# Layer 1 to layer 2 of a graph network: the step between them moved into the pipeline of the small networks

**Trace summary.** One profiled execution on the slowest core, in us unless ns is written; L12 is line 12 of the kernel. 1 busy time (PEld: TensorE's weight loads), 2 busy tenths in 40 slices (PEclk: granted clock), 3 DMA queues, 4 the chain that ended last, 5 costly groups with the idle time before them and its releaser, 6 DMA issues. The chain is left out here.

```text
span 9287.7 us, 75104 instructions
## 1 busy us (share of the span) xinstructions
PE 2007.5 (22%) x10154; PEld 1160.3 (12%) x10154; DVE 6317.5 (68%) x29224; ACT 2573.6 (28%) x7534; POOL 6683.8 (72%) x6679
## 2 busy tenths in 40 slices
PE   7599978640000000002344400000000000000000
PEld 4255534320000000001222200000000000000000
DVE  9799989842774444444777778989877898962222
ACT  0011111101220022222444445555432455530000
POOL 7777777777767777777776604777777777777777
PEclk9899999975555555555555555555555555555555
DMA  6222221223432222222222223333322333321110
GB/s 149 49 62 47 47 40 20 64 59 70 108 81 53 62 74 72 74 71 58 73 72 70 70 86 81 91 86 90 78 52 53 79 89 84 92 58 22 22 22 21
DMA packets 1016566, 616.19 MB, mean 66 GB/s; under 512 B 799773, under 2 KB 908124, under 8 KB 1016040
## 3 DMA queue, kind: packets, MB, share of 16 engines
q1 hardware_dynamic: 529320, 292.65, 12.2%
q0 software_dynamic: 213312, 215.45, 10.8%
q10 hardware_dynamic: 273536, 104.48, 4.2%
HBM read 344.29 MB, written 273.58 MB: 67 GB/s over the span
## 5 line engine op out<-in xcount | busy, mean ns | idle before, releaser
L1398 POOL DMA_INDIRECT work<-table,end_idx x3136 | 3072.0, 980 | 1375.2 <-issue 880.1
L1059 DVE SCALAR_TENSOR_TENSOR bank<-bank,same_run,work 128x64 f32<-128x64 f32 x3920 | 1124.5, 287 | 1425.8 <-DMA work<-table,end_idx 1424.5
L314 ACT ACTIVATE work<-work 128x64 f32<-128x64 f32 x4705 | 1600.8, 426 | 408.3 <-DVE work L305 408.3
L1077 PE MATMUL bank<-work,follows 128*128 128x64 f32 x20 | 6.9, 448 | 5374.2 <-DVE work L1073 5374.2
L1063 DVE SCALAR_TENSOR_TENSOR bank<-work,first_run,bank 128x64 f32<-128x64 f32 x3920 | 1096.1, 280 | 0.0
L1651 POOL DMA_INDIRECT acc<-nodes,work x784 | 783.8, 1000 | 315.6 <-issue 222.5
L682 POOL DMA_INDIRECT acc<-node_tab,acc x784 | 767.5, 979 | 258.2 <-issue 258.2
L300 ACT ACTIVATE work<-work 128x14 f32<-128x14 f32 (+2 forms) x535 | 113.7, 212 | 2981.7 <-DVE work L290 2534.7
L273 DVE BATCH_NORM_STATS2 work<-work 128x6 f32<-128x64 f32 x4705 | 633.8, 211 | 162.2 <-DMA work<-s_rec 139.8
L1077 PEld LDWEIGHTS bank<-work,follows 128*128 128x128 f32 x20 | 5.0, 311 | 5375.8 <-DVE work L1073 5375.8
L773 PE MATMUL bank<-work 128*128 128x392 f16 x1552 | 516.5, 333 | 0.0
(11 more groups left out here) (211 smaller groups left out, 7243.7 us busy)
## 6 DMA issues: line engine op xcount, KB each, us to landing
table<-work SPq DMA_DIRECT2D x336, 224.0 KB, 2.0
work<-table,end_idx POOLq DMA_INDIRECT x3136, 2.5
nodes<-zeros ACTq DMA_DIRECT2D x8, 3136.0 KB
work<-lowrow SPq DMA_DIRECT2D x196, 128.0 KB, 3.0
work<-in_x SPq DMA_DIRECT2D x56, 448.0 KB, 3.3
nodes<-work ACTq DMA_DIRECT2D x56, 448.0 KB, 3.6
work<-nodes SPq DMA_DIRECT2D x56, 448.0 KB, 4.8
nodes_out<-work SPq DMA_DIRECT2D x56, 448.0 KB, 2.8
```

The lines of the kernel that those rows point to most:

```text
L314: ins = nc.scalar.activation(to[:, j, :], rows[:, j, :], func, scale=self.r[:, j:j + 1], bias=self.b[:, j:j + 1])
L1059: nc.vector.scalar_tensor_tensor(self.at(t), self.at(t - 1), same_run[:, self.a, t:t + 1], rows[:, k, :], ALU.mult, ALU.add).then_inc(self ...
L1398: nc.gpsimd.indirect_dma_start(got[b][:, k, :], None, source, bass.IndirectOffsetOnAxis(ap=end_idx[:, a, t:t + 1], axis=0)).then_inc(got_i ...
```

**Starting point.**

| what | value |
|---|---|
| time, median of 3 runs | 9309.45 us (9309.21 to 9319.24) |
| profiled execution: its own time, its span | 9289.4 us, 9287.7 us |
| busy in the span: VectorE, GpSimd, ScalarE, TensorE | 68%, 72%, 28%, 22% |
| first and last store of `mlp_layer` to `xd` (groups) | start at 4358.9 us and 5403.6 us |
| stores of the last three groups to `xd` | start at 5391.39, 5399.18 and 5403.61 us |
| first hop of layer 2, 5664 to 6160 us: busy VectorE, GpSimd | 443.61 us, 377.67 us |
| 448 KB load `work<-in_x`, issue to landing (median) | 3.3 us |
| 224 KB store `table<-work`, issue to landing (median) | 2.0 us |

**Computes.**

```python
h = jnp.maximum(_layernorm(x, axis=-1), 0.0)
x = x + _L1_gnn_ref(h, edge_attr_32, ...)     # msgs = mlp(h)[src] * mlp(edge); segment_sum; layernorm * gamma + beta
h = jnp.maximum(_layernorm(x, axis=-1), 0.0)
x = x + _L2_gnn_ref(h, edge_index)            # three hops of segment_sum(w * x[src], dst), mean of the four states
h = jnp.maximum(_layernorm(x, axis=-1), 0.0)
x = x + _L3_gnn_ref(edge_index, h)            # the same form again
...
# in layer 2:
for _ in range(NUM_LAYERS):
    x = jax.ops.segment_sum(w[:, None] * x[src], dst, num_segments=n)
    out = out + x
return out / (NUM_LAYERS + 1)
```

**Modification.**

`between` is removed. Its work is done in `mlp_layer` instead, in groups of 7 columns: VectorE's `finish` also takes the statistics of the next normalisation from the finished rows, ScalarE scales the rows into `u` (7 activations) and normalises them into `y` (7 more), and one slot later VectorE's new `fourth` adds `y * deg` to `u`. SyncE stores `y` to `table[0]` and `u` to the new DRAM tensor `state`; ScalarE issues no store in the slots any more. ScalarE's order in a slot is new: the root for `y` ahead of the copies out of PSUM, the root for `o` ahead of the copies of the hidden layer, then scaling and the two normalisations. Its slots are unrolled, there are four buffers of `o`, and the drain has four slots where it had three. Since `acc` serves as gather buffers in `mlp_layer`, the first hop of layer 2 loads it from `state` in 7 parts of 56 columns (1,792 KB each), on SyncE's queue, ahead of that hop's other loads and stores. The counts of the runs are kept in `deg`, and that hop also computes `quarter` and `floor_`.

```diff
-        xd = dram("xd", [E + P, C])
+        state = dram("state", [E, C])
 ...
                         sp.wait_ge(s_tab, g + 1)
                         sp.dma_start(view[:, g * G:(g + 1) * G, :], tb[g % 2]).then_inc(s_st[g % 2], 16)
 
+                    if begin and a:
+                        for n in range(NT):
+                            cols = slice(n * T // NT, (n + 1) * T // NT)
+                            if n:
+                                sp.wait_ge(s_state, n * 16)
+                            sp.dma_start(acc[:, cols, :], by_partition(state)[:, cols, :]).then_inc(s_state, 16)
 ...
+                        if begin and a and g % TURN == 0:
+                            dve.wait_ge(s_state, (g // TURN + 1) * 16)
                         nc.vector.tensor_tensor(acc[:, cols, :], acc[:, cols, :], scan.rows(g), ALU.add
                                                 ).then_inc(s_acc, 1)
 ...
+                    if begin:
                         place.find(dve)
+                    if begin and a:
+                        nc.vector.reciprocal(quarter[:], quarter[:]).then_inc(s_cols, 1)
+                        nc.vector.tensor_scalar(floor_[:], deg[:], 16.0 * EPS, None, ALU.mult).then_inc(s_cols, 1)
+                        dve.wait_ge(s_cols, 2)
 ...
-            o = [take(G, C) for _ in range(2)]
-            o_fix, h_fix, x_fix = take(1, C), take(C), take(C)
+            o = [take(G, C) for _ in range(4)]
+            y, u = ([take(G, C) for _ in range(2)] for _ in range(2))
+            o_fix, y_fix, h_fix, x_fix = take(1, C), take(1, C), take(C), take(C)
 ...
                     for g in range(NG):
+                        if g >= 7:
+                            store(g - 7)
                         if g >= 4:
                             sp.wait_ge(s_msg, g - 3)
                         sp.dma_start(rec[g % 4], rview[:, g * G:(g + 1) * G, :]).then_inc(s_rec[g % 4], 16)
+                    for n in range(NG - 7, NG):
+                        store(n)
+                    for b in range(2):
+                        sp.wait_ge(s_st[b], 32 * (NG // 2))
 
 ...
                             act.wait_ge(s_o, g - 3)
                         ln_in.apply(act, got[b % TURN], h[b % 4], ACT.Relu, g, range(G)).then_inc(s_h, 1)
                         ln_in.apply(act, got[b % TURN], h[b % 4], ACT.Relu, g, range(G, 2 * G))
+
+                    def turned(i, b, g):
+
                         act.wait_ge(s_turn, g + 1)
                         if reused(i, b, 1):
                             act.wait_ge(s_z, g)
                         fl = ht.rearrange("p r e -> p (r e)")
 ...
                         if age(i, b, 0):
                             first(i, b, g)
+                        if age(i, b, 3):
+                            ln_y.root(act, g - 3)
+                        if age(i, b, 0):
+                            turned(i, b, g)
                         if age(i, b, 2):
                             ln_out.root(act, g - 2)
-                            ln_out.apply(act, o[b % 2], o[b % 2], ACT.Identity, g - 2)
+                        if age(i, b, 0):
+                            hidden(i, b, g)
                         if age(i, b, 3):
-                            act.wait_ge(s_out, g - 2)
-                            act.dma_start(oview[:, bass.ds((g - 3) * G, G), :], o[(b - 3) % 2]).then_inc(s_st[(b - 3) % 2], 16)
-                    slots(act, slot)
+                            scaled(g - 3)
+                        if age(i, b, 2):
+                            ln_out.apply(act, o[(g - 2) % 4], o[(g - 2) % 4], ACT.Identity, g - 2)
+                        if age(i, b, 3):
+                            ln_y.apply(act, o[(g - 3) % 4], y[(g - 3) % 2], ACT.Relu, g - 3)
+
+                    def scaled(n):
+
+                        r, f = o[n % 4], n % 2
+                        nc.scalar.activation(quarter[:, slice(n * G, (n + 1) * G)], deg[:, slice(n * G, (n + 1) * G)], ACT.Sqrt, scale=16.0
+                                             ).then_inc(s_root, 1)
+                        act.wait_ge(s_root, n + 1)
+                        if n >= 2:
+                            act.wait_ge(s_st[f], n // 2 * 32)
+                        for k in range(G):
+                            ins = nc.scalar.activation(u[f][:, k, :], r[:, k, :], ACT.Copy,
+                                                       scale=quarter[:, n * G + k:n * G + k + 1])
+                        ins.then_inc(s_u, 1)
+
+                    slots(act, slot, unrolled=True)
                     ln_fix.root(act, 0)
                     ln_fix.apply(act, o_fix, o_fix, ACT.Identity, 0)
                     act.wait_ge(s_fix, 5)
-                    act.dma_start(xd[E:E + P, :], o_fix.rearrange("p o d -> p (o d)")).then_inc(s_fst, 16)
-                    for b in range(2):
-                        act.wait_ge(s_st[b], 16 * (NG // 2))
+                    nc.scalar.activation(quarter[:, T:T + 1], deg[:, T:T + 1], ACT.Sqrt, scale=16.0).then_inc(s_root, 1)
+                    ln_yfix.root(act, 0)
+                    ln_yfix.apply(act, o_fix, y_fix, ACT.Relu, 0)
+                    ln_yfix.done(act, 0)
 ...
                     def third(i, b, g):
 
-                        if reused(i, b, 2):
-                            dve.wait_ge(s_st[b % 2], g // 2 * 16)
+                        if g >= 4:
+                            dve.wait_ge(s_u, g - 3)
+                            ln_y.done(dve, g - 4)
                         dve.wait_ge(*scan.summed(g + 1))
                         own = h[b % 4][:, G:2 * G, :]
                         if g == 0:
                             nc.vector.tensor_copy(h_fix, own[:, 0, :]).then_inc(s_own, 1)
-                        nc.vector.scalar_tensor_tensor(o[b % 2], scan.rows(g), res_col[:], own, ALU.mult, ALU.add
+                        nc.vector.scalar_tensor_tensor(o[b % 4], scan.rows(g), res_col[:], own, ALU.mult, ALU.add
                                                        ).then_inc(s_o, 1)
                         dve.wait_ge(s_o, g + 1)
-                        ln_out.stats(Chain(dve, s_dve_out, g * Norm.STEPS), o[b % 2], g)
+                        ln_out.stats(Chain(dve, s_dve_out, g * Norm.STEPS), o[b % 4], g)
 
                     def finish(i, b, g):
 
                         ln_out.done(dve, g)
                         c = Chain(dve, s_fin, g * 2)
                         own = got[b % TURN][:, G:2 * G, :]
-                        c.do(nc.vector.tensor_tensor(o[b % 2], o[b % 2], gb, ALU.mult))
+                        r = o[b % 4]
+                        c.do(nc.vector.tensor_tensor(r, r, gb, ALU.mult))
                         c.wait()
-                        c.do(nc.vector.tensor_tensor(o[b % 2], o[b % 2], bb, ALU.add))
+                        c.do(nc.vector.tensor_tensor(r, r, bb, ALU.add))
                         c.wait()
                         if g == 0:
                             nc.vector.tensor_copy(x_fix, own[:, 0, :]).then_inc(s_own, 1)
-                        nc.vector.tensor_tensor(o[b % 2], o[b % 2], own, ALU.add).then_inc(s_out, 1)
+                        nc.vector.tensor_tensor(r, r, own, ALU.add).then_inc(s_out, 1)
+                        dve.wait_ge(s_out, g + 1)
+                        ln_y.stats(Chain(dve, s_ydve, g * Norm.WEIGHTED), r, g, rdeg[:, 1, g * G:(g + 1) * G])
+
+                    def fourth(i, b, g):
+
+                        f = b % 2
+                        dve.wait_ge(s_u, g + 1)
+                        ln_y.done(dve, g)
+                        for k in range(G):
+                            ins = nc.vector.scalar_tensor_tensor(u[f][:, k, :], y[f][:, k, :], deg[:, g * G + k:g * G + k + 1],
+                                                                 u[f][:, k, :], ALU.mult, ALU.add)
+                        ins.then_inc(s_add, 1)
 
                     def slot(i, b, g):
                         if age(i, b, 0):
                             second(i, b - 1, g - 1)
                         if age(i, b, 0):
                             ln_in.shift(dve, g)
+                        if age(i, b, 4):
+                            fourth(i, b - 4, g - 4)
                         if age(i, b, 3):
                             finish(i, b - 3, g - 3)
                         if age(i, b, 2):
                             messages(i, b - 1, g - 1)
                         if age(i, b, 2):
                             ln_out.shift(dve, g - 2)
+                        if age(i, b, 3):
+                            ln_y.shift(dve, g - 3)
                         if age(i, b, 1):
                             sums(i, b - 1, g - 1)
 
 ...
+                    dve.wait_ge(s_root, NG + 1)
+                    c = Chain(dve, s_dve_fix, Norm.STEPS)
+                    c.do(nc.vector.tensor_scalar(acc_fix[:], f, quarter[:, T:T + 1], None, ALU.mult))
+                    ln_yfix.stats(c, o_fix, 0, rdeg[:, 1, T:T + 1])
+                    ln_yfix.shift(dve, 0)
```

(88 more changed lines are left out.)

**Estimate beforehand.** The prediction took `mlp_layer` to be bound by the order between VectorE and ScalarE, neither engine alone. Its terms, 9309 - 258 - 20 + 20 + 45, gave 9096 us, stated as 9100, between 9062 and 9155 us.

**After the run.** The edit saved 2.7% of the run time.

The changed kernel takes 9065.87 us, the median of 4 runs (9039.42 to 9074.03), against 9312.79 us for the kernel before in the same comparison (9309.21 to 9319.24). The ratio is 0.9729, with a 95% interval of 0.9708 to 0.9750 (the quotient of the two medians is 0.9735). The profiled execution took 9074.03 us, its span is 9072.3 us.

A forecast was written before the change was run, and what follows sets the result against it.

The forecast's parts named there:

- the price of the order: In each `mlp_layer` slot, VectorE idles 4.74 us for ScalarE's output root; with the root ahead of the hidden copies, it stops waiting.
- the moved VectorE work: Into each `mlp_layer` slot move 7 additions (1.4 us) and second statistics (2.3 us), about 3.8 us, less than the idle 4.74.
- The size of the slot: In `mlp_layer`, 19.3 us a slot instead of 19.67, so 56 slots give about 20 us back.
- the choice of ScalarE: In the `mlp_layer` slot, ScalarE's chain at 19.1 us against VectorE's 18.9 us; 19.3 us taken for the slot.
- The drain: At the end of `mlp_layer`, one slot more and longer steps, 20 us longer.
- The load of the state: In the hop behind, six state loads precede dense loads; VectorE starts some 60 us late, GpSimd stands about 40; 45 us added.
- The sum: Whole kernel: 9309 - 258 - 20 + 20 + 45 = 9096 us.
- The way to the other side: In `mlp_layer`, VectorE still waits for each root, slots grow over 5 us, ending about 9415 us; chance of slower 0.03.

**Why the change made the kernel faster, and where the forecast was off.**

**The main cause.** The change makes the kernel 2.7% faster, 247 us between the medians (9312.79 to 9065.87 us), because a stage between two others is gone, 258 us in which GpSimd did no gather, and its work fits into time in which VectorE stood idle inside the pipeline of the small networks ahead of it. From the pipeline's last gather to the next hop's first, 319.1 us became 82.3. The pipeline did not get longer for the work that it took in: its slot, the time for one of 56 groups, fell from 19.67 to 18.66 us, and its gathers span 1037.5 us instead of 1080.2. The hop behind lost 30.5 us again, because its first loads now stand in SyncE's queue behind those of the state.

**What makes the work fit is the order on ScalarE.** Before, VectorE waited 4.74 us in each slot for a small square root (0.2 us, for the output's normalisation) that stood on ScalarE behind the copies of the hidden layer, which wait for TensorE. The changed order puts the root ahead of them, and the wait is gone. With that root alone put back behind the copies, the changed kernel's slot took 20.61 us with 1.95 us of waiting, and the ratio to the kernel before went from 0.9729 to 0.9836, some 100 us of the 247. With the root alone moved ahead in the kernel before, that kernel took 9178.39 us against 9286.19 us, so 108 us came from one call moved, without touching the stage between. The forecast had this step right: it took the idle 4.74 us to be the price of the order, and to hold the moved VectorE work.

**The size of the slot was the term that missed.** The forecast reckoned VectorE's chain at 18.9 us and ScalarE's at 19.1 us, took ScalarE for the engine that ends the slot, and with 0.2 us on top came to 19.3 us a slot, so 20 us back over the pipeline. Measured were 18.66 us and 42.7 us. The step that failed is the choice of ScalarE. In the trace ScalarE waits for VectorE three times in a slot (0.84, 0.77 and 1.72 us) and for TensorE once (1.51 us), while VectorE has no idle time. VectorE's own terms give the slot: 19.67 us less the idle 4.74 and plus what moved in, which the forecast had at 3.8 us, are 18.7 us, and not the 18.9 that it wrote. The moved work took 1.4 us for the additions and 2.25 us for the statistics. A smaller part of the miss: seven of the new activations on ScalarE only scale, and took 1.78 us, 0.25 each, where the forecast had put them at 0.34 us from rows of the normalising ones. With 1.2 us of VectorE's work taken out of each slot, the slot fell from 18.6 to 18.1 us and VectorE waited 0.53 us for gathers, which shows that VectorE set it, with the gathers close behind.

**The drain was near.** The way out of the pipeline behind its last gather was put at 20 us longer. From the last gather to the next hop's first, 319.1 us less the 258 us of the stage and the entry into the next leaves 61 us before, and 82.3 us were measured after: 21 us. That hangs on the marker. By the starts of VectorE's first step on each group, the pipeline took 1024.1 us for 1077.5, so 53 us came back in the slots, and what is behind grew by 32 us; the gathers ran some 16 us ahead of VectorE at the end of the old pipeline, and 5 us at the end of the new one. Slots and drain together are 21.5 us less by both markers, where the forecast had them cancel.

**The load of the state cost what was forecast in kind, less in size.** The forecast said that six of seven loads stand ahead of the dense loads on SyncE's queue, at 10 us each, so VectorE starts 60 us late and GpSimd stands for 40; the sum took 45 us, 5 more than that stand, for which it gave no reason. Each load landed in 6.9 us, VectorE waited 50.4 us and started 49 us later than before, GpSimd waited 29.3, and the hop grew by 30.5 us. The 10 us came from small loads (448 KB in 3.3 us, 224 KB in 2.0) drawn out in a straight line; 1,792 KB in 6.9 us are moved faster than that line says. GpSimd's gap and the hop's growth agree, so the stall was not regained. With the state loaded piece by piece behind the dense loads, the hop took 524.6 us (524.4 before), and the kernel 9006.18 us, a ratio of 0.9700. So the order of the queue was the whole price, and the added bytes had none that shows.

**The sum.** Forecast were 258 + 20 - 20 - 45 = 213 us of gain and 9096 us, given as 9100, between 9062 and 9155; the time is 9065.87. The forecast started from 9309 us, and the measured ratio gives 9057 us from there, just under its range. Slots and drain, forecast to cancel, gave 21.5 us, and the load cost 14.5 us less (30.5 for 45). That is 36 us, the difference between 213 and the 249 us of the stages.

**The way to the other side did not come.** The forecast's strongest rival supposed that VectorE would still wait for its roots behind ScalarE's longer queue, with 300 us lost. That needs the old order: with it VectorE did wait again, but 1.95 us a slot, and the kernel was still 1.6% faster than before.

**What to carry to other kernels.**

When an engine stands idle in each round of a pipeline, look at what the other engine did just before it gave the signal: a 0.2 us operation queued behind a wait for a third engine cost 108 us here, and moving it needs no other change. Such idle time is also room to move a whole stage into; the price of the move is then read from the engine that ends the round afterwards. Here that is VectorE: the old round less its idle time and plus the work that it takes in is 18.7 us, and 18.66 us were measured. Bulk loads that are needed late should not be queued as a block ahead of small loads that are needed at once; spread over the loop, the same bytes were free.

**What the runs showed of the hardware.**

- A gather's time on GpSimd is not fixed. Its mean between 4400 and 5200 us was 957 ns with the root moved ahead in the kernel before, 1006 ns before the change, 1026 ns after it, and 989 ns with VectorE 1.2 us lighter. What is over the median of 944 ns falls on gathers that start while VectorE works on two SBUF operands of 448 or 896 elements. In the slot shown, three gathers do so, with 0.96, 0.32 and 0.28 us of the operation still to run, and took 1.77, 1.15 and 1.09 us. Each got longer by what was left less some 0.12 us. After the change 130 of 601 gathers in that stretch start so, and they hold all of the some 49 us by which the gathers exceed 944 ns each; the other 471 took 943 ns in the mean. The gathers of the other three kernels named divide in the same way. The Trainium skill, on the page "SBUF — State Buffer", section "SBUF: two separate sides", says that VectorE and GpSimd share one pair of SBUF ports, that the one which starts first holds it for its whole instruction, and that a VectorE operation with two SBUF inputs takes it only against a GpSimd operation that reads SBUF. By that rule, the trace agrees in time; that it is the gather's reading of its row numbers which is held up is not shown.
- Seven activations of 64 columns took 1.78 us with a scale alone, and fourteen took 4.75 us with a scale and a bias for each row: 0.25 and 0.34 us each.
- Unchanged code varies between profiled runs: the last hop of layer 0 spans 992 to 1023 us, by the first and last scatter of its rows, in six profiled runs of this study (992 to 1003 us in five of them, 1023 us in that of the changed kernel). That is as much as the load of the state costs, so such terms are read from their stage, not from the whole time.
